# Five probe rounds in place of six in the threshold search of a graph block

### Which function is being tuned?

```python
def _adj_from_feats(Xa, W1, W2, W3):
    logits = (Xa @ W1) @ W2 @ (Xa @ W3).T
    idx = jnp.argsort(-logits, axis=1)
    vals = jnp.take_along_axis(logits, idx, axis=1)
    csum = jnp.cumsum(jax.nn.softmax(vals, axis=1), axis=1)
    k_i = jnp.sum(csum < 0.9, axis=1) + 1
    keep = ...                       # the k_i largest of each row
    return jax.nn.softmax(jnp.where(keep, logits, -jnp.inf), axis=1)

for s in range(2):
    A = _adj_from_feats(Xa, W1, W2, W3)
    Xf, Xb, Xa = Rf @ Xf, Rb @ Xb, A @ Xa      # Rf, Rb: adj + I, scaled by row and column sums
    Z = Z + Xf @ U1[s] + Xb @ U2[s] + Xa @ U3[s]
x = x + layernorm(h + Z) * gamma + beta        # h = relu(layernorm(x)), Xf = Xb = Xa = h at first
```

### What was edited?

```diff
-    ROUNDS = 6
-    AIMS = (6.0, 5.0, 4.0, 4.0)
+    ROUNDS = 5
+    AIMS = (6.0, 5.0, 5.0)
```

### What does the profiler show before the change?

The page is one execution under the profiler, slowest core; times in us unless marked ns, Lnnn a source line. Parts: engine busy times, 40 slices in busy tenths (PEclk is TensorE's granted clock), DMA queues, the critical chain, the costliest instruction groups (busy, mean ns, idle before and its releaser), DMA issues.

```text
span 1525.7 us, 13659 instructions
## 1 busy us (share of the span) xinstructions
PE 1155.1 (76%) x4532; PEld 810.4 (53%) x4532; DVE 1222.3 (80%) x1946; ACT 561.5 (37%) x1244; POOL 243.5 (16%) x149
## 2 busy tenths in 40 slices
PE   3788789689874989990688568931980559999998
PEld 2456566568653644440445244511550547888887
DVE  2699878979795089997899989998999881777784
ACT  3455353355221257940556456630110132211110
POOL 0000011120110100211021002000110540543430
PEclk9989899899996999995799879975995789999999
DMA  5023110211100010210011101100020000122211
GB/s 166 1 97 111 70 63 17 73 70 39 63 8 5 14 56 12 92 69 35 0 37 67 35 1 50 55 35 0 28 83 0 26 1 0 60 93 93 90 68 38
DMA packets 22598, 73.22 MB, mean 48 GB/s; under 512 B 2896, under 2 KB 11024, under 8 KB 16368
## 3 DMA queue, kind: packets, MB, share of 16 engines
q1 hardware_dynamic: 16192, 60.86, 11.3%
q10 hardware_dynamic: 4608, 6.29, 1.1%
q0 software_dynamic: 1712, 5.12, 1.0%
HBM read 63.87 MB, written 8.39 MB: 47 GB/s over the span
## 4 chain that ended last, share of the span: by engine, by line
DVE 55%; PE 33%; issue 6%; ACT 4%; DVEq 1%; POOL 1%; DMA 1%; ACTq 0%; POOLq 0%
PE pM L1367 27%; DVE junk L868 16%; DVE low L910 5%; DVE top L912 5%; DVE low L966 4%; DVE nmax L846 3%; PE pL L1367 3%; DVE low L950 2%; PE pM L1477 2%; DVE em L975 1%; DVE em L939 1%; ACT ew L506 1%; DVE low L964 1%; DVE stats L807 1%; DVE junk L968 1%
## 5 line engine op out<-in xcount | busy, mean ns | idle before, releaser
L1477 PE MATMUL pM<-ident,em 128*128 128x128 f32 x448 | 68.2, 303 | 240.7 <-DVE dinv L1161 239.8
L1367 PE MATMUL pM<-g,adjb 128*128 128x512 f32 x512 | 222.9, 592 | 0.5 <-ACT g L596 0.5
L564 ACT ACTIVATE emt<-pM 128x512 f32<-128x512 f32 x128 | 70.7, 596 | 384.6 <-PE pM L1477 384.6
L868 DVE SCALAR_TENSOR_TENSOR junk<-ew,cur 128x2048 uint8<-128x2048 f32 x88 | 203.4, 2366 | 3.4 <-issue 2.6
L1477 PEld LDWEIGHTS pM<-ident,em 128*128 128x128 f32 x448 | 59.3, 157 | 256.4 <-DVE dinv L1161 247.5
L1367 PEld LDWEIGHTS pM<-g,adjb 128*128 128x128 f32 x512 | 97.1, 190 | 117.7 <-issue 115.8
L1367 PE MATMUL pM<-r,emt 128*128 128x256 f32 x512 | 128.2, 406 | 9.7 <-ACT emt L564 9.7
L1367 PE MATMUL pM<-xc,emt 128*128 128x256 f32 x512 | 124.1, 397 | 2.2 <-ACT emt L564 1.1
L1367 PE MATMUL pM<-xc,adjb 128*128 128x257 f32 x512 | 119.6, 387 | 7.7 <-ACT ew L506 5.3
L1367 PEld LDWEIGHTS pM<-r,emt 128*128 128x128 f32 x512 | 103.0, 205 | 32.6 <-issue 9.8
L1367 PE MATMUL pM<-r,adjb 128*128 128x258 f32 x512 | 114.2, 380 | 1.2 <-issue 1.0
(11 more groups left out here) (299 smaller groups left out, 2012.2 us busy)
## 6 DMA issues: line engine op xcount, KB each, us to landing
adjb<-in_adjt SPq DMA_DIRECT2D x48, 1024.0 KB, 4.8
pu_spill<-pub ACTq DMA_DIRECT2D x16, 256.0 KB, 2.2
pub<-pu_spill SPq DMA_DIRECT2D x16, 256.0 KB, 5.1
r<-in_x SPq DMA_DIRECT2D x1, 2048.0 KB, 8.3
z_spill<-aux POOLq DMA_DIRECT2D x16, 128.0 KB, 2.2
xc<-z_spill POOLq DMA_DIRECT2D x1, 2048.0 KB, 9.4
g<-in_x SPq DMA_DIRECT2D x1, 2048.0 KB, 11.1
out_x<-ew ACTq DMA_DIRECT2D x16, 128.0 KB, 1.7
```

The costliest lines, as they stand in the source:

```text
L564: act.activation(emt[:, 4 * c:4 * c + 4, :], pT[1 - c % 2][:, :], ACT.Copy).then_inc(s_et, 1)
L868: passes.append(mark(dve.scalar_tensor_tensor(like_ew(junk[:, t % 2, :], t), ew_of(t), cur[:, col(t), 0:1], ew_of(t), ALU.is_ge, ALU.mult, ...
L1367: return pe.matmul(out, lhs, rhs, start=(k == 0), stop=(k == n - 1))
L1477: ins = pe.transpose(pT[1 - c % 2][:, m * P:(m + 1) * P], columns(em_of(T), T, i), ident[:, :])
```

### How fast was the old version?

| what | before |
|---|---|
| median of 3 runs, us | 1531.62 |
| profiled execution, us | 1527.91 |
| its span, us | 1525.7 |
| VectorE busy, us | 1222.3 (80%) |
| TensorE matmul busy, us | 1155.1 (76%) |
| ScalarE busy, us | 561.5 (37%) |
| chain that ended last: VectorE | 55% of the span |
| chain that ended last: TensorE | 33% of the span |
| line 868 in that chain | 16% of the span |

### What was predicted before the run?

The prediction took VectorE to bound the kernel where the change acts. Three rounds saved 32.8 us, less about 4 us for waits on logits, leaving some 29 us with no added retry: about 1503 us, range 1477 to 1556.

### Faster or slower?

Slower: a run takes 3.1% more time than it did.

The kernel takes 1577.39 us (median of 4 runs, 1572.22 to 1579.41) against 1530.76 us: a ratio of 1.0309, 95% interval 1.0288 to 1.0331, 46.6 us more. The profiled execution spans 1577.6 us, the one before 1525.7 us.

A forecast was written before the change was run, and what follows sets the result against it.

The forecast's parts named there:

- The size of the removed work: Step 1's probe rounds on VectorE: one fewer in each of three quads, 3 x 10.93 = 32.8 us less.
- I take off about 4 us for that in all: Second pair's logits in step 1: VectorE, asking about 11 us sooner, waits for TensorE; some 29 us remain.
- TensorE's work between two rows: Between two sets of logits: a tile's transposes, its attention product and an adjacency product, roughly 26 us.
- Likeliest is that the same one tile retries: Step 1's search: five rounds leave the one 28 us retry seen with six, none added; about 1503 us.
- odds of 52 in 100 for faster: Whole kernel: chance 0.52 of faster by over 0.5%, against 0.12 within 0.5% and 0.36 slower.
- The rival: Step 1's search: two more tiles retry, 2 x 28 us against 29, about 1559 us; slower by over 0.5%: 0.36.

### Why was the prediction wrong?

The forecast was 1503 us, faster, with a range of 1477 to 1556 us. The measured time is 1577 us.

The main cause is that with one round fewer, two more tiles of step 1 needed a retry, the extra search of a tile in which some row's cut is still missing after the last round: four retries in place of two. With the retries of step 1 left out, the kernel with five rounds takes 1469.11 us, against 1577.39 us with them: 108.3 us for four. With six rounds it is 1475.26 against 1528.68 us: 53.4 us for two. The two more are therefore worth 54.9 us. The removed rounds, one in each of three quads (groups of four tiles), gave back only 6.2 us (1475.26 less 1469.11). The sum is 48.7 us slower; measured are 46.6. (The kernel after was timed beside other runs of the kernel before, 1530.76 us; by the ratios, 1.0309, 0.9617 and 0.9647, the two retries are 51.8 us and the rounds 4.6, which leaves 47.2.)

**The size of the removed work was right.** The prediction counted three rounds of 10.93 us, 32.8 us of VectorE's time. The change takes the round out ahead of the masks of the quad's second pair of tiles, where two rows of logits are still to come in quads 1 and 2. Taken out behind the last row of logits instead, with three rounds ahead of those masks and two behind, the three rounds brought 30.5 us (1475.26 to 1444.74, both without retries).

**The step that failed first: "I take off about 4 us for that in all".** The prediction took this off the 32.8 us because VectorE, a round earlier, would have to wait for TensorE's logits. With retries left out, the waits for TensorE grew by 21.8 us. VectorE releases a pair when its masks are done, and TensorE then takes it up. Between the release of a quad's first pair and the last row of logits TensorE has two tiles and half of a third to transpose and multiply, two adjacency products and three rows of logits to make, and ScalarE's exponentials stand between those rows. In quad 1 this took 76.3 us before and 76.4 us after. VectorE did a round less in that time and waited: 14.1 us more for rows of logits over the step (21.5 against 7.4 us, without retries), and 7.7 us more for the mask buffer, which is free only when TensorE has transposed the tile in it. Two smaller losses are not TensorE's pace: the pauses at the test for a retry grew by 1.7 us, and the tail behind quad 3 by 2.1 us, from 57.1 to 59.2 (with three rounds ahead and two behind it was 59.4). All together that is 25.6 of 32.8 us. Quads 1 and 2 gave 0.0 and 1.0 us, quad 3 gave 8.0: there are no rows of logits left to make for a further quad.

The trace of before had shown this. In quad 1 VectorE waited 1.06 us for the last row of logits, at 811.44 us. So TensorE already set the length of that stretch, and what was taken from VectorE ahead of that wait came out as more wait. In quad 2 there was no such wait:

```profile
962.71 2.29 DVE L846 TENSOR_REDUCE nmax<-pL 128x1 f32<-128x2048 f32 x1
```

But the last of that row's eight matmuls, 0.38 us long, had begun at 961.66 us, so TensorE was only about 0.7 us ahead, and a whole round less gave 1.0 us. The prediction looked at one row of logits, in quad 2, and put TensorE's work between two rows at roughly 26 us. TensorE began the rows of quad 1 at 746.05, 777.31 and 809.44 us, 31.3 and 32.1 us apart; the first row's own matmuls, 2.3 us, and the wait of 2.69 us for an exponential were not in the 26. VectorE was busy 162.42 of 178.09 us in that quad, 91%, and still 10.8 us less work shortened it by nothing. The Trainium skill, in Perfetto Trace Analysis, Identifying the Most-Contended Engine, says to find the engine with the highest occupancy and to optimize it first. By that rule VectorE was the engine to relieve, and here that did not help. The Trainium skill, in Perfetto Trace Analysis, Optimization Strategy, then looks for the gaps on that engine and for what ends each. The trace agrees: the 1.06 us gap named TensorE.

**The step that failed second, and decided the sign: "Likeliest is that the same one tile retries".** The prediction read one retry in the trace of before and expected it to stay alone. The trace has two, the other at 706.9 us, of a tile of the first quad. With five rounds there are four. Which rows stay open can't be read from a trace, and the prediction said so; a retry at 28 us was nearly as dear as the three rounds together were worth, and that made the odds of 52 in 100 for faster too kind. With the last round's aim put back from 5 entries above the target to 4, so that all five rounds are those of before, there are five retries and 1602.05 us. So the sixth round had been settling three tiles, and the aim of 5 wins one of them back.

**The rival was right in kind.** The prediction named two more retries at 28 us each as the way to the slower side, with about 1559 us. A retry costs about 27 us of the time, for two in six rounds (26.7 each) and for four in five rounds (27.1 each). Little of it is hidden behind TensorE: in quad 1 TensorE had already been idle 46.95 us when the release behind the retry came. The rival's 1559 us fell 18 us short, because it also counted on 29 us back from the rounds; with 6.2 us in their place it gives 1531 + 56 - 6 = 1581 us.

### What carries over to other kernels?

Before taking work off the busy engine, look for the wait that ends the loop it stands in: if it is on another engine, however short, or if that engine is hardly ahead, the work is better taken from the other part of the loop. Here a round in each of three quads was worth 30.5 us behind the last row of logits and 6.2 us ahead of it. An approximate search with a repair branch has to be priced with the branch: one tile in the branch cost about 27 us, as much as 2.5 rounds over a whole quad, and the trace gives the count of repairs today but not how many rows are one round away from it. Three rounds ahead and two behind with their retries in place were not run; with 108.3 us for four retries on top of 1444.74 us, an estimate is 1553 us, still slower than six rounds.

### What had not been expected of the hardware

A retry costs more than its instructions. In both kernels VectorE stands idle 2.2 to 2.6 us before the first instruction of a retry and 3.2 to 3.6 us after its last test of whether rows are still missing, about 6 of the 27 us. Quad 1 with six rounds agrees: with the retry it is 26.8 us longer (178.09 against 151.30), and VectorE works 20.7 us more (162.42 against 141.73). The runs do not show why it stands idle there.

TensorE pays again for being held up. In quad 1 of the kernel after, after 46.8 us with almost no work, its granted clock was 0.50 in the release's first transposes (its level of 1.2 GHz) and 0.68 on average in the attention product behind them, where 16 matmuls took 5.31 us; 16 of the same shape took 3.69 us at 1.00 (2.4 GHz), 33 us later. It fell again, to 0.70 on average from 748.7 to 754.4 us, after 4.8 us in which TensorE had 2.11 us of work while it waited for an exponential. The Trainium skill, in TensorE: Matmul & The Clock Gate, The HAM clock gate, has these two levels and a fall after idling; the rows agree. So a part of the 76 us that set the pace is the clock, 1.6 us in the first of these products alone; no run measures the whole of it.
